# The products without use inside the pair loops of two attentions taken out

## The edit

`FILL_STEP` says how many such products stand at three places of each turn of the pair loop, for the first and the second attention. All become zero; the four at the head of the first attention (`FILL_FRONT`) stay, as do those between the stages. Each attention had 11 of them by `FILL_STEP` (two in each of the turns 0 to 4, one in turn 5), 22 in all. A `pe_fill` of zero products also drops its wait for the bank.

```diff
-FILL_FRONT, FILL_STEP = (4, 0), ((1, 1, 0), (1, 1, 0))
+FILL_FRONT, FILL_STEP = (4, 0), ((0, 0, 0), (0, 0, 0))
```

## The program it belongs to

```python
h = concatenate([tokenizer(x), txt], axis=1)              # 16 x 178 x 192
# first attention: 12 heads of 16, a token doesn't see itself (mask)
attn = einsum('bihd,bjhd->bhij', q, k) * scale
attn = softmax(where(mask, -inf, attn))
h = h + (attn @ v) @ w_proj + b_proj                      # on layernorm(h)
# second attention: logits are z-scored along the keys
logits = gamma * zscore(einsum('bqhd,bkhd->bhqk', Q, K) * hd ** -0.5)
x = layernorm(src + (softmax(logits) @ V) @ Wo.T + bo)    # src = layernorm(h)
# experts: 4 of 192 -> 768 -> 192, the top 2 weighted, one more layernorm
h = h + layernorm(x + experts(x))
```

## The kernel as it stood

| | before |
|---|---|
| time, median of 3 runs | 212.76 us (211.08 to 214.43) |
| the profiled execution: its time, and its span on the slowest core | 212.33 us, 210.4 us |
| spans of the 8 cores | 204.4 to 210.4 us |
| mean granted TensorE clock of the cores | 0.976 to 0.995 of full speed |
| TensorE busy | 190.0 us, 90% of the span |
| VectorE, ScalarE, GpSimd busy | 50%, 45%, 33% |
| chain that ended last, share of TensorE | 85% |
| products without use (line 917), all stages | 71, 379 ns median each |

### One profiled run, no edit

One profiled execution on the slowest core, in us unless ns is written; L12 is line 12 of the kernel. 1 busy time (PEld: TensorE's weight loads), 2 busy tenths in 40 slices (PEclk: granted clock), 3 DMA queues, 4 the chain that ended last, 5 costly groups with the idle time before them and its releaser, 6 DMA issues.

```text
span 210.4 us, 3806 instructions; the slowest of 8 cores (204.4 to 210.4 us)
## 1 busy us (share of the span) xinstructions
PE 190.0 (90%) x1422; PEld 139.3 (66%) x1422; DVE 105.4 (50%) x266; ACT 94.4 (45%) x243; POOL 70.1 (33%) x135
## 2 busy tenths in 40 slices
PE   0399699999999999999899999998989999999980
PEld 0399598867555545476577554545559988889970
DVE  0139954631765554621223775644584633366755
ACT  2043313546553663223135964563337574666601
POOL 4079900289985480039997000000120000000000
PEclk9999969999999999999699999999999999999996
DMA  6999992000002207400000000000000000000001
GB/s 121 264 241 239 256 377 87 5 2 3 0 0 51 102 0 280 172 3 0 0 0 3 0 2 3 0 2 3 0 0 3 0 0 0 3 0 0 0 0 54
DMA packets 3099, 11.97 MB, mean 57 GB/s; under 512 B 451, under 2 KB 1418, under 8 KB 2826
## 3 DMA queue, kind: packets, MB, share of 16 engines
q1 hardware_dynamic: 2496, 11.39, 18.3%
q10 hardware_dynamic: 586, 0.35, 0.9%
HBM read 11.47 MB, written 0.27 MB: 56 GB/s over the span
## 4 chain that ended last, share of the span: by engine, by line
PE 85%; DVE 4%; DMA 4%; issue 3%; ACT 3%; SPq 0%; ACTq 0%; DVEq 0%
PE PS L986 10%; PE PS L958 10%; PE PS L803 7%; PE PS L917 7%; PE PS L726 5%; PE PS L744 4%; PE PS L863 4%; PE PS L412 4%; DMA haar<-in_haar 4%; PE PS L896 4%; PE PS L492 3%; PE PS L384 2%; PE PS L419 2%; PE PS L509 2%; PE PS L373 2%
## 5 line engine op out<-in xcount | busy, mean ns | idle before, releaser
L1465 DVE TENSOR_TENSOR hid_lo<-hid,hid_hi 128x370 fp32r<-128x370 f32 x24 | 13.1, 545 | 20.1 <-ACT hid L1224 16.5
L1168 ACT ACTIVATE probs<-PS,mx 128x178 f32<-128x178 f32 x72 | 23.1, 422 | 0.1
L1342 DVE TENSOR_REDUCE mx<-PS 128x2 f32<-128x356 f32 x36 | 17.8, 523 | 9.9 <-PE PS L757 8.4
L1177 DVE COPY turned<-PS 128x384 f32<-128x384 f32 x24 | 13.1, 554 | 17.3 <-PE PS L803 17.3
L1221 ACT ACTIVATE hid_hi<-PS,late 128x370 fp32r<-128x370 f32 x24 | 13.7, 570 | 17.6 <-PE PS L986 17.6
L917 PE MATMUL PS<-mask_txt,ident_bf 128*128 128x512 bf16 x71 | 20.8, 387 | 0.0
L958 PE MATMUL PS<-hid_hi,w_parts 128*128 128x370 f32 x72 | 20.2, 335 | 0.0
L803 PE MATMUL PS<-early,probs 128*128 128x128 f32 (+1 forms) x108 | 18.0, 278 | 1.8 <-ACT probs L1168 1.0
L803 PEld LDWEIGHTS PS<-early,probs 128*128 128x128 f32 (+1 forms) x108 | 11.6, 141 | 8.2 <-issue 7.0
L958 PE MATMUL PS<-hid_lo,w_parts 128*128 128x370 f32 (+1 forms) x48 | 15.9, 331 | 0.0
L1177 ACT COPY turned<-PS 128x342 f32<-128x342 f32 x12 | 5.3, 445 | 21.9 <-PE PS L803 21.9
(11 more groups left out here) (253 smaller groups left out, 418.7 us busy)
## 6 DMA issues: line engine op xcount, KB each, us to landing
w<-in_w SPq DMA_DIRECT2D x1, 2304.0 KB, 8.8
w<-in_w SPq DMA_DIRECT2D x1, 1536.0 KB, 22.8
w<-in_w_rest SPq DMA_DIRECT2D x2, 768.0 KB, 14.2
w_qk<-in_w_qk SPq DMA_DIRECT2D x2, 576.0 KB, 17.1
rows<-in_rows SPq DMA_DIRECT2D x1, 768.0 KB, 18.5
w_pw<-in_w_pw SPq DMA_DIRECT2D x1, 720.0 KB, 17.1
pl_cols<-in_pl_cols SPq DMA_DIRECT2D x1, 576.0 KB, 9.5
pg_cols<-in_pg_cols SPq DMA_DIRECT2D x1, 576.0 KB, 12.1
```

The lines of the kernel that those rows point to most:

```text
L1168: ins = nc.scalar.activation(probs[:, (TILES * pair + tile) % PRING, j, 0:T], by_two(bank_of(s, pair, cell))[:, i, :], ACT.Exp, bias=cell_ ...
L1177: copy(turned[:, pair, :, at:at + n], PS[:, T_BANKS[s][u % len(T_BANKS[s])], 0:PBLOCKS * 128].rearrange("p (c j) -> p c j", c=PBLOCKS)[:, ...
L1342: nc.vector.tensor_reduce(cell_pair(mx, pair, cell), by_two(bank_of(s, pair, cell)), AX.X, ALU.max, negate=True).then_inc(mx_ready, 1)
```

## A guess before measuring

In the pair loops TensorE is busy almost throughout, but many products stand in waits for ScalarE's fixed chain. 212.8 - 2.5 = 210.3 us, with half a clock drop allowed on average: 211.0 us, range 207.8 to 217.5 us.

## Measured

The kernel now needs 9.3% more time.

The kernel became slower: 232.07 us against 212.76 us, both medians of five executions; the ratio is 1.093, with a 95% interval of 1.087 to 1.100.

A forecast was written before the change was run, and what follows sets the result against it.

The forecast's parts named there:

- the price and the number of the drops: Clock loss of about 1.7 us a drop, read between the attentions (clock 0.66 over 5 us); half a drop allowed on average.
- half a drop: Average allowance for clock falls as the waits of turns 1 and 4 grow; forecast goes from 210.3 to 211.0 us.
- the prediction's own 210.3 us without a drop: Whole kernel with the saving of 2.5 us taken off 212.8 us, before any allowance for the clock.
- The chain through ScalarE: Turn 1, image tile to text tile: copy and two exponentials take 1.70 us whatever TensorE does, so removing products saves nothing.
- the same wait of turn 4: Turn 4 ends in turn 1's wait for ScalarE; without products it grows from 0.2 to about 0.8 us, saving nothing.
- The saving: Pair loops: 0.5 us in turn 0, 0.55 in turn 2, 0.2 in turn 3; 1.25 us an attention, 2.5 in all.
- turns 4 and 5 save nothing: Pair loop: turn 4 ends in turn 1's wait for ScalarE, turn 5 assumed to as well, so no time comes back.
- The strongest way to the other side: Clock falls in both text-turn waits of both attentions, four times 1.7 us: 217 us; slower by over 2% has chance 0.27.

## Review

### Why the prediction was wrong

**What was forecast and what came.** The forecast was 211.0 us, 0.8% faster, in a range of 207.8 to 217.5 us; the kernel took 232.07 us, 9.3% slower.

**The main cause.** The loop of an attention has six turns, one for each pair of heads, 0 to 5. With the 22 products without use gone (products of TensorE whose result nobody reads), TensorE waits 0.75 to 0.79 us for ScalarE in turn 1 of each attention, and around this wait the granted clock falls to half, in the traced execution on all eight cores and in both attentions. It stays there for 24 to 31 us, until the last turn of the loop. That made the two attentions of the slowest core 9.72 and 9.43 us longer, which is nearly all of the loss. Three runs tie it to turn 1. With the four products of turn 1 alone put back, the clock held in 14 of the 16 attentions of the traced execution (the kernel took 211.9 and 218.5 us). With those four alone left out, it fell in 11 of 16 (226.9 to 239.6 us). With all 22 left out and ScalarE's work reordered so that the wait is gone, it fell in none of 16 in the traced execution (206.9 us; three others took 218.7 to 222.6 us).

**The step that failed: the price and the number of the drops.** The prediction took the loss of a drop from a place between the attentions, 5 us at a clock of 0.66, "a loss of about 1.7 us", allowed "half a drop on average", and set the worst case at four drops, 217 us. There the clock came back after 3.4 us. Inside a pair loop it did not come back before the last turn, and one fall made an attention 8.5 to 11.2 us longer, with what the missing products give back already taken off. There were two falls on each core of the traced execution, not half a one. The place from which the price was read had other work behind it than the place to which it was taken (while the clock was down there, four products with 178 columns and two without use with 512, all on 128 rows); that this is why the clock came back sooner there was only argued. For the number of drops the prediction gave no row: before the change the wait between the attentions, 0.74 us, stood on all eight cores, and the clock fell there on two. (Half a drop would also give 210.3 + 0.85 = 211.2 us, not 211.0.) By an estimate these terms are nearly the whole miss: against an attention at full clock without the products of turns 0, 2 and 3, the falls of the slowest core cost 36.76 - 26.55 = 10.21 and 35.67 - 25.75 = 9.92 us, and the prediction's own 210.3 us without a drop plus 20.1 us is 230.4 us.

**The chain through ScalarE: right for turn 1, not for turn 4.** The prediction said that turn 1 has a fixed chain of 1.70 us (image tile turned, copied by ScalarE, two exponentials, text tile turned), that its products save nothing, and that the wait would grow from 0.2 to about 0.8 us. After the change the distance was 1.69 us and the wait 0.79 us, and with the products of turn 1 alone left out, where the clock held, an attention took as long as before (27.05 against 27.04 us). It said the same wait of turn 4. With the clock up and no products there, that turn had two waits, 0.55 us ahead of the mix of values and 0.19 us ahead of the text tile, and the clock did not fall at them.

**The saving: right in kind, a little too high.** It was put at 1.25 us an attention, 2.5 us in all: 0.5 in turn 0, 0.55 in turn 2, 0.2 in turn 3. With the products kept in turns 1, 4 and 5 alone, and the clock up, an attention became 0.49 us shorter by turns 2 and 3 (forecast 0.75). Turn 0 gave 0.45 us in the first attention, and 0.55 us in the second: from the first attention's first output product on 64 columns to the second's first turned text tile it was 35.86 us on the cores that kept the clock there, and 35.31 us without these products. That is 2.0 us in all. That kernel took 209.0 and 209.3 us in two executions and over 220 us in two others. That turns 4 and 5 save nothing was right too: with and without their products an attention took 26.55 us.

**The strongest way to the other side.** The prediction gave a slower result a chance of 0.27, by falls of the clock in the waits of turns 1 and 4 of both attentions. The kind of event was right, and its place in turn 1; its 217 us was too low by the same mis-sized price.

**What is not settled.** The wait is neither needed nor enough. With the four products of turn 1 alone left out, the same 0.79 us passed without a fall in 5 of 16 attentions. With the 22 products made on 32 of the 128 rows the waits were short (0.16 us), and still the clock fell in the second attention on all eight cores (228.4 us). With the products of turn 1 alone put back it fell on two cores in turn 0 of the second attention, ahead of that wait. With the products out and the wait taken away by another order of ScalarE's work, the three slower executions had one to three cores at a lower clock; where these fell was not traced. Nor was every execution of the changed kernel as even as the traced one: in two others three cores had a mean clock of 0.925 to 0.936 and spans of 211.8 to 215.1 us, which looks like one fall instead of two (an estimate: a fall of 27 us at half clock takes 0.064 off the mean of a span of 214 us, two take 0.12 off one of 225 us, as on the cores of the traced execution). What decides whether a given wait brings the clock down stays open.

### What to carry to other kernels

Here products without use that stood in a wait cost nothing while the clock was up: before taking such products out for the time in their rows, ask which wait they fill, and judge by the granted clock of that stretch. Price a fall of the clock by how long the work behind it keeps the clock down, not by a fall somewhere else: here 8.5 to 11.2 us against 1.7 us. If a wait can be removed by reordering another engine (0.79 us gone by moving one copy behind two exponentials), that may be the better filler, but time it over several executions and look at the slowest core: in one execution seven cores kept a mean clock of 0.955 or more, the eighth had 0.914, and the kernel took 218.7 us.

### What the runs showed of the hardware

- A busy row does not show the clock, and here a full one did not lift it. On the slowest core TensorE's row read 5.00 of 5 us in four of the five stretches at 0.50 (4.79 in the fifth, with a wait of 0.21 us), and the clock stayed at half for 24 to 31 us. The Trainium skill, "TensorE: Matmul & The Clock Gate", Part 1, says that the clock has two states, and that the throttled one is the default and activity releases it. The trace agrees on the two levels (1.00 and 0.50 in these stretches), and shows that this loop's products, one behind the other, did not release it before the last turn.
- A wait of less than a microsecond can go with a fall of the clock, and need not. At 0.75 to 0.79 us in turn 1 without products it fell in 16 of 16 attentions, with only turn 1 emptied in 11 of 16, and at a wait of 0.74 us between the attentions in 18 of 64. The same page of the Trainium skill (TensorE: Matmul & The Clock Gate, "A second HAM failure mode") tells of a kernel whose frequent short idle times between groups of products made the clock swing between its two levels. Here, after such a wait, it fell and did not swing back before the loop's last turn.
- The rows of a product made a difference to the clock, not only the time it takes: 512 columns on 128 rows held it in the second attention, 512 columns on 32 rows, in the same places, lost it on eight of eight cores.
- Two products without use in a turn, which kept the clock up, brought a fallen one back only late: with turn 1 alone left empty, it stayed at half for 14 to 35 us.
